# Audio tower on eight cores: the bias rows' transfers issued from SyncE's queue instead of ScalarE's

**Profiler page.** The page is one execution under the profiler, slowest core; times in us unless marked ns, Lnnn a source line. Parts: engine busy times, 40 slices in busy tenths (PEclk is TensorE's granted clock), DMA queues, the critical chain, the costliest instruction groups (busy, mean ns, idle before and its releaser), DMA issues.

```text
span 156.3 us, 5573 instructions; the slowest of 8 cores (153.1 to 156.3 us)
## 1 busy us (share of the span) xinstructions
PE 125.2 (80%) x2292; PEld 97.4 (62%) x2292; DVE 103.4 (66%) x273; ACT 55.2 (35%) x185; POOL 53.5 (34%) x118
## 2 busy tenths in 40 slices
PE   5968400389999999999508999999899999995881
PEld 5958400289899999898403435423477677884671
DVE  3492003889888878874464296799858988549852
ACT  3333201146667666556100226266526435000000
POOL 7002202499700000000021000030087998988830
PEclk9999655556999999999955699689999999999779
DMA  4899994000000000000000000000000000000001
GB/s 51 254 261 263 399 339 163 0 0 4 8 6 4 4 4 4 4 4 4 4 8 4 4 0 0 4 0 0 0 0 4 0 4 2 0 4 0 0 4 50
DMA packets 3699, 7.32 MB, mean 47 GB/s; under 512 B 1495, under 2 KB 1944, under 8 KB 3672
## 3 DMA queue, kind: packets, MB, share of 16 engines
q1 hardware_dynamic: 2606, 6.91, 14.5%
q10 hardware_dynamic: 1066, 0.01, 0.4%
HBM read 6.72 MB, written 0.20 MB: 44 GB/s over the span
## 4 chain that ended last, share of the span: by engine, by line
PE 53%; POOL 12%; DVE 8%; DMA 8%; issue 7%; ACTq 5%; ACT 3%; SPq 1%; DVEq 0%; POOLq 0%
PE pairs L968 45%; DMA early<-weights_dram 8%; PE bank L968 7%; POOL summed L475 4%; ACTq L866 4%; POOL summed L470 4%; DVE total L804 2%; POOL ys L480 1%; POOL rs L415 1%; POOL summed L478 1%; DVE early L801 1%; DVE xp L550 1%; ACT w_hi L858 1%; ACTq L863 1%; POOL ys L479 1%
## 5 line engine op out<-in xcount | busy, mean ns | idle before, releaser
L968 PE MATMUL pairs<-h_hi,w_hi 128*128 128x49 f16 x492 | 35.1, 189 | 0.4 <-issue 0.4
L968 PE MATMUL pairs<-w_p,w_f 128*128 x270 | 27.6, 257 | 0.0
L968 PEld LDWEIGHTS pairs<-h_hi,w_hi 128*128 128x128 f16 x492 | 26.6, 100 | 0.8 <-issue 0.3
L884 ACT ACTIVATE h_hi<-pairs 128x98 f16<-128x98 f32 x82 | 20.0, 257 | 17.5 <-PE pairs L968 16.3
L968 PE MATMUL pairs<-h_hi,w_lo 128*128 128x49 f16 x324 | 25.7, 183 | 0.5 <-issue 0.5
L968 PEld LDWEIGHTS pairs<-w_p,w_f 128*128 128x128 f16 x270 | 21.4, 100 | 5.6 <-issue 2.7
L968 PE MATMUL pairs<-h_lo,w_hi 128*128 128x49 f16 x324 | 23.1, 184 | 0.6 <-DVE h_lo L563 0.3
L968 PEld LDWEIGHTS pairs<-h_hi,w_lo 128*128 128x128 f16 x324 | 18.5, 96 | 0.7 <-issue 0.7
L563 DVE TENSOR_TENSOR h_lo<-h_f,h_hi 128x98 f16<-128x98 f32 x52 | 13.8, 266 | 7.1 <-ACT h_f L886 6.4
L968 PEld LDWEIGHTS pairs<-h_lo,w_hi 128*128 128x128 f16 x324 | 17.7, 96 | 1.3 <-issue 0.7
L751 DVE TENSOR_TENSOR w_f<-xs,keep 128x1536 f16<-128x1536 f16 x15 | 15.2, 1036 | 2.5 <-ACT keep L926 2.5
(11 more groups left out here) (201 smaller groups left out, 256.5 us busy)
## 6 DMA issues: line engine op xcount, KB each, us to landing
w_f<-w_dram SPq DMA_DIRECT2D x4, 512.0 KB, 13.6
w_f<-w_dram SPq DMA_DIRECT2D x4, 480.0 KB, 12.5
early<-taps_dram SPq DMA_DIRECT2D x1, 512.0 KB, 5.7
early<-weights_dram SPq DMA_DIRECT2D x1, 512.0 KB, 12.1
early<-x_dram SPq DMA_DIRECT2D x1, 414.0 KB, 7.7
early<-weights_dram SPq DMA_DIRECT2D x1, 384.0 KB, 10.2
early<-x_dram SPq DMA_DIRECT2D x1, 311.0 KB, 8.1
early<-weights_dram SPq DMA_DIRECT2D x1, 195.5 KB, 10.1
```

Source lines behind the costliest of these rows:

```text
L884: a.activation(h_hi[l][:, :, to:to + SEG], z, ACT.Tanh, scale=1 / WSCALE).then_inc(hi_ready, 1)
L968: return mm(z, w, x, start=start, stop=True, skip_group_check=True)
```

**Old kernel.**

| | before |
|---|---|
| median of 3 runs | 162.63 us (158.11 to 163.34) |
| the profiled execution, its time | 158.0 us |
| its span, slowest core (core 2) | 156.3 us (the cores: 153.1 to 156.3) |
| busy: PE, DVE, ACT, POOL | 80%, 66%, 35%, 34% |
| 18.0 to 24.7 us: PE, DVE, ACT, POOL busy | 1.18, 0.00, 0.01, 0.00 us; DMA 0.99 |
| 24.7 to 33.0 us: PE, DVE, ACT, POOL busy | 2.78, 5.65, 1.61, 4.21 us; DMA 0.10 |
| SyncE's issues of the eight tree loads w_f | from 6.97, 5.68 us in all |
| VectorE's first use of a tree load | 34.73 us |
| granted clock, 12 to 18, 18 to 33, 33 to 41.5 us | 0.92, 0.50, 0.73 |

**Computes.**

```python
def reference(x, ...):                       # x: 8 x 750 x 64
    w_eff = cos(phases) * w_real - sin(phases) * w_imag
    h = conv1d(x, w_eff)                     # 16 taps, VALID: 8 x 735 x 64
    h = h + rnn(layernorm(h))                # two tanh layers of 256, then fc to 64
    h = h + tree(layernorm(h))
    return h

def _rnn_layer(inp, W_ih, W_hh, b_ih, b_hh):
    pre = einsum('bsi,hi->bsh', inp, W_ih) + (b_ih + b_hh)
    step = lambda h, p_t: tanh(p_t + h @ W_hh.T)      # scanned over the sequence

def tree(x):                                 # per token, 8 levels, 255 nodes
    for level in range(8):
        score = x . w1s[node] + b1s[node]
        out += (x @ w2s[node] + b2s[node]) * gelu(abs(score))
        node = node * 2 + (score > 0) + 1
```

**Modification.** SyncE's stream now waits for the bias parts (s_bias_lo at 2), issues the six row transfers, and then issues the tree loads, which stood there before without a wait ahead of them. ScalarE's stream loses the wait and the six issues. Nothing else differs.

```diff
@@ block.sync
             for i, part in enumerate(weight_parts):
                 sp.dma_start(w_f32[:, part], weights[:, part]).then_inc(s_wload[i], 16)
 
+            sp.wait_ge(s_bias_lo, 2)
+            for half in range(2):
+                sp.dma_start(bias_w[half:half + 1, 0:2 * H].rearrange("o (p j) -> o p j", p=P),
+                             bp_layers[:, half, :]).then_inc(s_rows, 16)
+                sp.dma_start(w_lo[CH + half:CH + half + 1, 0:H].rearrange("o (p j) -> o p j", p=P // 2),
+                             bp_layers[0:P // 2, half, :]).then_inc(s_rows, 16)
+            for half in range(2):
+                sp.dma_start(bias_w[half:half + 1, 2 * H:].rearrange("o (p j) -> o p j", p=REST_ROWS),
+                             bp_rest[:, half, :]).then_inc(s_rows, 16)
             sp.dma_start(w2t_f[:, :, :], w2_top).then_inc(s_w2load[0], 16)
             for g, part in enumerate(w2_parts):
                 sp.dma_start(w2_f[:, part, :], w2[:, part, :]).then_inc(s_w2load[g], 16)
@@ block.scalar
             for i, part in enumerate(weight_parts):
                 act.wait_ge(s_wload[i], 16)
                 a.activation(w_hi[:, part], w_f32[:, part], ACT.Copy, scale=WSCALE).then_inc(s_whi, 1)
-            act.wait_ge(s_bias_lo, 2)
-            for half in range(2):
-                act.dma_start(bias_w[half:half + 1, 0:2 * H].rearrange("o (p j) -> o p j", p=P),
-                             bp_layers[:, half, :]).then_inc(s_rows, 16)
-                act.dma_start(w_lo[CH + half:CH + half + 1, 0:H].rearrange("o (p j) -> o p j", p=P // 2),
-                             bp_layers[0:P // 2, half, :]).then_inc(s_rows, 16)
-            for half in range(2):
-                act.dma_start(bias_w[half:half + 1, 2 * H:].rearrange("o (p j) -> o p j", p=REST_ROWS),
-                             bp_rest[:, half, :]).then_inc(s_rows, 16)
             for half in range(2):
                 act.wait_ge(s_conv, half + 1)
                 a.activation(xrow[:, half * HALF:(half + 1) * HALF, :].rearrange("p t c -> p (t c)"),
                              p_conv[half][:, 0:HALF * CH], ACT.Copy, scale=1 / WSCALE).then_inc(s_hc, 1)
```

**Forecast.** ScalarE's own instruction stream was taken to bound the first 33 us; 156.3 - 8.0 gave 148.3 us of span, about 154 scaled to the median or 150 from the profiled time; forecast 152.5 us, range 148 to 157.5.

**Outcome.** Change in run time: -3.5%.

| | before | with the change |
|---|---|---|
| time, median of 10 runs | 162.83 us (158.11 to 165.2) | 156.21 us (151.79 to 159.43) |
| ratio | | 0.9646, 95% interval 0.9517 to 0.9775 |
| profiled execution, its time | 158.0 us | 158.19 us |
| its cores' spans, median | 155.1 us | 149.1 us |

The change is faster, by 3.5% with an interval of 2.3 to 4.8%. The median over all cores and executions fell from 154.5 to 149.25 us, by 3.4%.

What follows compares the result with a forecast made beforehand.

Steps and rivals of the forecast that it cites:

- its sum: Whole span: 156.3 us less the 8.0 us by which the chain from ScalarE's copy moves, giving 148.3 us.
- the stretch: The first 33 us, between the convolution and the first recurrent step, said to be bound by ScalarE's instruction stream, not arithmetic.
- The gap of 7.98 us: On ScalarE from 16.71 us, the weights' last high part, to the copy at 24.69; holds only bias-row issues.
- Its size, 8.0 us: ScalarE's copy of the convolution and the chain behind it start sooner by 24.69 - 16.71 = 8.0 us.
- VectorE's wait: Before the first low parts: VectorE, wanting the delayed tree loads at 26.7 us, may wait 0 to 2 us.
- That the rows would land at 20 to 21 us: Bias rows, issued on SyncE, land at 20 to 21 us; TensorE would want them at about 21.5.
- That the rest of the program simply moves along: Everything behind ScalarE's copy, the steady recurrence included, comes 8.0 us sooner.
- its way to the other side: Delayed tree loads hold VectorE and compete with recurrence instruction fetches, 9 us or more, giving 164 us; slower by over 2% 0.03.

**Why the prediction held, and what its sum lacked.**

The main cause, outright: the six small bias-row transfers now go ahead of the 4 MB of tree loads and out of ScalarE's stream, so both waits before the recurrence, for ScalarE's copy of the convolution and for the rows themselves, end about 9 us sooner. ScalarE's copy starts at 15.09 us instead of 24.41 (medians of the cores), and the recurrence's steady run starts 9.3 us sooner. Of this 6.0 us is left in the span. By the median over the cores of all executions ("the median core" from here on) the kernel took 154.5 us before and 149.25 with the change. Both halves are needed. With the rows issued by SyncE but behind the tree loads, the copy came at 16.35 us and the median core stayed at 154.4 us, because TensorE waited 9.1 to 10.8 us, by core, for the rows to land. With the tree loads merely held until the bias parts were ready and ScalarE still issuing, the copy came at 27.82 us and the median core rose to 157.9. With the tree loads held until the rows had landed and ScalarE still issuing, the copy came at 19.04 us and the median core was 152.05 beside 154.9 before on the same chip, about half of the change's gain.

- That ScalarE's own stream bounds the stretch, by the row issues between the weights and the copy: right. The gap of 7.98 us ahead of the copy became 0.47 us, a wait for the convolution.
- Its size, 8.0 us: too small. It was 9.3 us in the median, since with the tree loads held back the weights ended at 14.55 us on core 2 and not at 16.71. The prediction had named 1 to 2 us for this, beside its sum, as set off against VectorE's wait.
- That the rows would land at 20 to 21 us, about when TensorE wants them: nearly right. The first recurrent product came at 21.60 us on core 2, 1.57 us after its inputs were ready, and at 22.50 on core 7, 2.92 us after. On core 2 this cost nothing, as the second half of the inputs set the steady run; on core 7 the second half came 1.4 us later for it.
- That VectorE might wait 0 to 2 us for the later tree loads: with the change it waited for none of them, on any core. On core 2 the first use followed at 25.02 us without a gap.
- That the rest of the program simply moves along: this step failed. The sum gave nothing to the tree loads running into the recurrence; the prediction had this only as its way to the other side, where the loads compete with instruction fetches for 9 us or more. It measured 2.3 us in the rough turns, the recurrence's first steps with one fp16 product (8.73 to 11.04 us), where TensorE's stream stands still for 1.6 to 3.1 us on every core, and 0.5 us more in the exact turns behind them, those with high and low parts (32.87 to 33.34). With six of eight tree loads left out, the pause was gone on all cores, the two stretches were 8.62 and 32.88 us, and the median core was 3.1 us faster than the change. The competition with instruction fetches was named rightly and its size was not: on all 24 profiled cores with a pause TensorE went on 1.25 to 1.54 us after a 16 KB instruction packet had come, late among the tree loads, however long the pause was.
- The account, in medians of the cores: 9.3 us sooner at the copy, 6.6 at the first full-precision tanh, 6.1 at the end of the exact turns (73.85 to 67.73) and 6.0 in the span (155.1 to 149.1); so nearly all that was given back was given back in the recurrence. By these starts it is 3.2 us, by the median lengths of the two stretches 2.8, as medians do not add up exactly. The sum of 8.0 had one term 1.3 too small and lacked one of about 3, so its two misses partly cancelled, which was luck.
- The forecast of 152.5 us with 148 to 157.5 held the measured 156.21, which lies in its upper part. The 152.5 was drawn halfway towards 150, which starts from the profiled time of 158.0 and not from the median that is forecast; from the median before, 162.83, the 8.0 us alone give 154.8, and the 6.0 us that were left give 156.8.

The Trainium skill, in "DMA: Bandwidth & Descriptors", section "Issuing engines are not separate DMA queues", says that transfers run on the same 16 engines whoever starts them, and that issuing on several engines saves only the issuer's time, "which is usually small relative to the DMA itself". This case fits the first half: the last pair of issues took 1.46 us on SyncE and 1.48 on ScalarE where no tree loads were in flight, and 8.24 and 10.57 us beside them, so moving to the other queue did not get out of their way. The second half did not hold beside the tree loads: an issuer's time of 6.13 us for one pair was what the kernel before waited for.

The Trainium skill, in "Runtime: NRT & Kernel Launch", section "Instruction fetch mechanics", says that an engine's instructions are refilled in blocks of 16 KiB by a DMA queue while the current ones run, and calls the cost "mostly hidden". The packets of 16384 bytes in these traces agree. In the kernel before the refill was hidden: TensorE passed this place without a pause, 2.8 to 3.4 us after the packet had come. With the tree loads beside it the pause was 1.6 to 3.1 us, if the pause is indeed this refill, as its end at 1.25 to 1.54 us behind the packet suggests.

**What to carry to other kernels.**

Small transfers that something early waits for belong ahead of bulk loads that are wanted late. Here the order brought 5.4 us of the 9.3 at the copy, the other queue 3.9, and the other queue without the order nothing in the end. Look at the time of the issue itself in the timeline, and where it is many times its quiet value, something else is in flight. Moving the issue off a computing engine pays only if the data also lands sooner; find every wait that ends near the same time before counting the gain. Bulk loads put off into a busy stretch can cost there what no wait on their data shows, here some 3 us of 9.3.

**What was not expected of the hardware.**

- The issue of a pair of these transfers (109 pieces of 6 bytes each) took 1.46 to 1.56 us in quiet, and 6.13, 8.24 and 10.57 us on one core of each of three kernels with the tree loads in flight (4.4 to 11.6 us over all their cores), on either queue. Nearly all of the hold falls on the second of the pair, the last of the six: on core 2 before, the fifth issue took 0.69 us and the sixth 5.41. Whether the queue is full or the descriptors are slow to be written was not told apart.
- Holding bulk loads back to the wrong moment was worse than not holding them: the median copy went from 24.41 to 27.82 us when the tree loads started with the rows' issues and not 9 us ahead of them.
- TensorE's stream paused with no releaser in the kernels whose tree loads ran into the rough turns: on all eight cores with the change (1.6 to 3.1 us, in both profiled executions), and for 1.4 to 2.2 us on seven cores and 0.6 us on one where the loads were held to the rows' landing. In the other kernels no core paused there. TensorE went on 1.25 to 1.54 us after an instruction packet on each of the 24 cores, and on the 32 cores without a pause this packet had come 2.75 to 3.77 us ahead.
